# A weight transfer takes every other field or tile, in rows of 512 bytes

## The chip, the cores and the metric

The program runs on the 8 cores of one Trainium2 chip. Each core computes 128 of the 1024 rows of the batch and holds all weights; the cores do not talk to each other. The metric is the device time of the slowest core in microseconds.

## The reference

Each of 1024 samples looks up 39 embedding rows of 16 numbers. Three layers of a compressed interaction network follow, all in f32: each multiplies every field of the input with every channel of the layer before, for each of the 16 dimensions, and mixes the products with a weight. The sums over the 16 dimensions, with 16 dense inputs, go through a small MLP.

```python
e = jnp.stack([tbl_0[ids[:, 0]], ..., tbl_38[ids[:, 38]]], axis=1)   # 1024 x 39 x 16
x0 = xk = e
for W in (f0, f1, f2):          # 39*39 x 128, 128*39 x 128, 128*39 x 128
    z = jnp.einsum('bfd,bgd->bfgd', x0, xk).reshape(b, f * g, d)
    xk = jnp.einsum('bpd,pm->bmd', z, W)
    outs.append(xk)
h = jnp.concatenate([jnp.concatenate(outs, axis=1).sum(-1), dense_ctx], axis=1)
h = jnp.maximum(h @ W_top1 + b_top1, 0.0)
h = jnp.maximum(h @ W_top2 + b_top2, 0.0)
y = h @ W_top3
```

## The kernel before

A core's 128 samples are 16 chunks of 8 samples, and 8 samples times 16 dimensions are the 128 columns of a chunk. Chunks are grouped in 10 blocks: two of one chunk, six of two chunks, two of one chunk. Ids are turned to table rows on GpSimd (L451), which then gathers embeddings by indirect transfers (L401), three for block 0, three for block 1, five for each wide block.

The start, block 0. VectorE spreads each of the three gathers over columns (`spread_rows`, L638, writes e_x), TensorE places them (`place_cols`, L794), VectorE wraps the result (`wrap_cols`, L647 and L650, x_wrap), ScalarE copies it to x_cols (`move_cols`), TensorE rotates (L805, L807), ScalarE copies the base (`copy_base`). VectorE adds the swapped weights of layer 0 to w0 (L736), forms the products of fields (L620), and TensorE multiplies them with w0 (`layer0`, L828). ScalarE rounds the result to float32r (`m0_high`, m_hi), VectorE takes the rest (m_lo), and the products of layer 1 start: `inner_products`, three matmuls a unit (L848, L849, L852), w_hi with m_hi, w_lo with m_hi, w_hi with m_lo. From there on TensorE runs units to the end, with the work of the next block between them.

Weights. Layer 1's weight w1 (128 partitions x 39 fields x 128, f32) lands in w1_in, which shares its memory with g2 (the profile shows it as g). It comes in six pieces, fields 0 to 8, 8 to 16, 16 to 24, 24 to 32, 32 to 36 and 36 to 39 (W1_PIECES), each in two transfers on one semaphore. ScalarE rounds piece p to w_hi when both have landed (`w1_high`), and VectorE or, for the last two pieces, GpSimd subtracts to w_lo (`w1_low`, L722, L446). Layer 0's weight w0 (120 partitions x 7 tiles x 128) and its swapped partner come in two transfers each. In DRAM both have the same layout as in SBUF: one partition's fields lie behind each other.

All these transfers are issued by ScalarE, before it computes anything: w0, piece 0 of w1, the swapped w0, then pieces 1 to 5, sixteen issues in all (L319, L320, L314, L315). Behind them in ScalarE's order stand w1_high(0), move_cols(0), copy_base(0), w1_high(1), m0_high(0), w1_high(2), w1_high(3), then unit 0 and unit 1, and w1_high(4) and w1_high(5) behind unit 1. SyncE's queue carries ids, the identity and the mask first, then for blocks 2 on the stores of gathered rows to DRAM, four copies of each row of 64 B (`store_x`, L361), and the loads of x from there (`load_x`, L377 and L374), whose rows are as wide as the block, 512 B or 1024 B.

Of the kernel before, what the change touches and what calls it, by code (L numbers as in the profile page):

```python
# [46 lines left out]
L0 = 7  # L47
XP = F + 1
KR = SH * XP
# [133 lines left out]
def cin_tower(nc, a, out):  # L183
    with ExitStack() as ctx:
        def sb(name, shape, dt=F32):
            return ctx.enter_context(nc.sbuf_tensor(name, shape, dt))
# [4 lines left out]
        def sem(name):  # L191
            return ctx.enter_context(nc.semaphore(name))
# [35 lines left out]
        half = sb("half", [P, 2, M])  # L228
# [12 lines left out]
        w1_in = g2[:, 0:F]  # L241
# [22 lines left out]
        s_w0_in = sem("s_w0_in")  # L264
        s_masks = sem("s_masks")
        s_w1_in = [sem(f"s_w1_in{p}") for p in range(len(W1_PIECES))]
# [43 lines left out]

        def load_w1(eng, p):
            lo, hi = W1_PIECES[p]
            half = (lo + hi + 1) // 2
            eng.dma_start(w1_in[:, lo:half], a["w1"][:, lo:half]).then_inc(s_w1_in[p], 16)  # L314
            eng.dma_start(w1_in[:, half:hi], a["w1"][:, half:hi]).then_inc(s_w1_in[p], 16)  # L315

        def load_w0(eng, dst, src):
            half = L0 // 2
            eng.dma_start(dst[0:KR, 0:half], src[:, 0:half]).then_inc(s_w0_in, 16)  # L319
            eng.dma_start(dst[0:KR, half:L0], src[:, half:L0]).then_inc(s_w0_in, 16)  # L320

        def h1_bank(m):

# [157 lines left out]
        def _(act):  # L481
# [72 lines left out]

            act.wait_ge(s_ids_first, 16)
            load_w0(act, w0, a["w0"])
            load_w1(act, 0)
            load_w0(act, w0_swapped, a["w0_swapped"])
            for p in range(1, len(W1_PIECES)):
                load_w1(act, p)  # L560
# [466 lines left out]
```

## Time and profile before

| | us |
|---|---|
| median of three runs | 196.81 (195.96 to 198.5) |
| the profiled execution, whole | 196.15 |
| span of its slowest core, core 1 | 194.3 |
| spans of the eight cores | 190.4 to 194.3 |

The page of the profile belongs to core 1. Its first part gives TensorE 178.2 us of matmuls (92% of the span), VectorE 136.8, ScalarE 122.8 and GpSimd 139.4. Its second part cuts the span in 40 slices of 4.86 us; a digit is the busy share in tenths, and PEclk is the share of TensorE's clock that was granted. A queue's line has its packets, MB, and the share of the time of all 16 DMA engines; q10 is ScalarE's queue, q1 SyncE's, q0 GpSimd's. A row of the timeline has its start, its duration, the engine, the line, the operation, out<-in, and in brackets the idle time before it and what ended it; an engine with a q behind its name is issuing a transfer. A row of the chain has start, duration and what the chain went through. A row of a window has the busy time of TensorE's matmuls, its weight loads, VectorE, ScalarE and GpSimd, each with a count, then the granted clock, the DMA share and GB/s. The row of a line has the shortest, median and longest duration in ns; landing is the time from issue to the last byte's signal.

### The profile page before, as it was taken

To read this page: it belongs to the slowest core of one execution; us is meant where nothing else is said; L and a number is where in the kernel's file an instruction comes from. 1 tells how busy PE (TensorE), PEld (TensorE's weight loads), DVE (VectorE), ACT (ScalarE), POOL (GpSimd) and SP (SyncE) were. 2 spreads that over 40 slices of the span, in tenths; PEclk is the share of its full clock that TensorE was granted. 3 is DMA by queue.
4 is the path that set the end of the run, shared out by engine and by line. 5 is a ranking of instruction groups with operands and counts; after the bars stand their busy time and mean duration, and the time that the engine had idled before them with its cause. 6 is when DMAs were issued, how large, how long until landed. Compare 5 with 4: busy or idle time off the path is not lost.

```text
span 194.3 us, 3160 instructions; the slowest of 8 cores (190.4 to 194.3 us)
## 1 busy us (share of the span) xinstructions
PE 178.2 (92%) x884; PEld 144.4 (74%) x884; DVE 136.8 (70%) x382; ACT 122.8 (63%) x432; POOL 139.4 (72%) x128
## 2 busy tenths in 40 slices
PE   0926698999999999999999999999999999979995
PEld 0826587787778878877887787768878878868994
DVE  0119267697895997699689949994998798983012
ACT  0033176385875895798579767965896998872002
POOL 3777228899997799999999998998797398270000
PEclk9985559999999999999999999999999999999999
DMA  1998562264245103972393149532300000000000
GB/s 26 230 290 203 43 159 53 22 142 79 23 106 111 17 8 72 265 218 25 92 266 74 14 104 267 136 91 32 106 0 0 2 0 5 2 0 0 3 0 0
DMA packets 32086, 15.97 MB, mean 82 GB/s; under 512 B 20647, under 2 KB 29892, under 8 KB 32068
## 3 DMA queue, kind: packets, MB, share of 16 engines
q1 hardware_dynamic: 28456, 12.03, 27.2%
q10 hardware_dynamic: 2268, 3.42, 6.3%
q0 software_dynamic: 1344, 0.32, 2.9%
q8 instruction: 7, 0.11, 0.2%
q14 instruction: 11, 0.09, 0.2%
HBM read 14.64 MB, written 1.12 MB: 81 GB/s over the span
## 4 chain that ended last, share of the span: by engine, by line
PE 84%; DMA 4%; issue 4%; another core or an unknown queue 3%; DVE 2%; ACT 1%; POOL 1%; DVEq 0%; ACTq 0%
PE u_ps L848 21%; PE u_ps L849 19%; PE u_ps L852 19%; PE m_ps L828 12%; PE g_ps_low L877 5%; PE g_ps_low L867 3%; DMA emb<-in_tables,at_row 3%; PE u_ps L882 1%; DMA ids<-in_ids 1%; PE m_ps L817 1%; DVE z L620 1%; PE m_ps L882 1%; POOL emb L401 1%; PE m_ps L794 1%
## 5 line engine op out<-in xcount | busy, mean ns | idle before, releaser
L483 ACT ACTIVATE prod<-u_ps,x_cols 128x128 f32<-128x128 f32 x300 | 85.9, 379 | 29.6 <-PE u_ps L852 24.4
L679 DVE SCALAR_TENSOR_TENSOR acc_v<-u_ps,x_cols,acc_v 128x128 f32<-128x128 f32 x284 | 78.1, 339 | 18.3 <-issue 18.1
L848 PE MATMUL u_ps<-w_hi,m_hi 128*128 128x512 f32 (+1 forms) x160 | 70.0, 438 | 2.8 <-ACT m_hi L483 1.7
L424 POOL TENSOR_TENSOR acc_p<-acc_p,prod 128x512 f32<-128x512 f32 (+1 forms) x50 | 63.4, 1269 | 12.1 <-DVE prod L687 4.0
L849 PE MATMUL u_ps<-w_lo,m_hi 128*128 128x512 f32 (+1 forms) x160 | 63.0, 393 | 0.0
L852 PE MATMUL u_ps<-w_hi,m_lo 128*128 128x512 f32 (+1 forms) x160 | 62.9, 393 | 0.0
L401 POOL DMA_INDIRECT emb<-in_tables,at_row x42 | 47.4, 1129 | 8.4 <-issue 4.8
L848 PEld LDWEIGHTS u_ps<-w_hi,m_hi 128*128 128x128 f32 x160 | 30.4, 190 | 13.1 <-DVE acc_v L679 3.5
L852 PEld LDWEIGHTS u_ps<-w_hi,m_lo 128*128 128x128 f32 x160 | 30.4, 190 | 6.6
L849 PEld LDWEIGHTS u_ps<-w_lo,m_hi 128*128 128x128 f32 x160 | 30.6, 191 | 5.0
L828 PE MATMUL m_ps<-z,w 120*128 120x256 f32 (+1 forms) x140 | 30.5, 352 | 0.7 <-issue 0.7
L828 PEld LDWEIGHTS m_ps<-z,w 120*128 120x128 f32 x140 | 25.0, 203 | 4.8 <-issue 1.1
L620 DVE TENSOR_TENSOR z<-x_rot 120x768 f32<-120x768 f32 (+3 forms) x24 | 21.4, 924 | 0.0
L424 POOL TENSOR_TENSOR acc_p<-prod 128x512 f32<-128x512 f32 x10 | 13.0, 1297 | 3.6 <-ACT prod L483 3.6
L483 ACT ACTIVATE acc_v<-u_ps,x_cols 128x128 f32<-128x128 f32 x40 | 11.5, 384 | 1.0 <-PE u_ps L852 0.6
L483 ACT ACTIVATE x_diag<-x_cols,mask 128x78 f32<-128x78 f32 (+1 forms) x40 | 11.3, 425 | 0.0
L909 PE MATMUL u_ps<-ident 128*128 128x128 f32 x22 | 5.3, 428 | 4.9 <-DMA ident<-in_ident 4.9
L483 ACT ACT_TABLE_LOAD x1 | 1.3, 1283 | 12.7 <-issue 12.7
L483 ACT ACTIVATE m_hi<-m_ps 128x256 fp32r<-128x256 f32 (+1 forms) x10 | 3.5, 346 | 9.2 <-remote 6.0
L877 PE MATMUL g_ps_low<-g,w 128*128 128x128 f32 x78 | 9.0, 276 | 0.0
L877 PEld LDWEIGHTS g_ps_low<-g,w 128*128 128x128 f32 x78 | 8.8, 192 | 0.1
L909 PEld LDWEIGHTS u_ps<-ident 128*128 128x128 f32 x22 | 4.9, 331 | 4.9 <-DMA ident<-in_ident 4.9
(73 smaller groups left out, 135.2 us busy)
## 6 DMA issues: line engine op xcount, KB each, us to landing
x_rot<-x_block SPq DMA_DIRECT2D x6, 480.0 KB, 7.9
x_rot<-x_block SPq DMA_DIRECT2D x6, 360.0 KB
g<-in_w ACTq DMA_DIRECT2D x8, 256.0 KB
w<-in_w SPq DMA_DIRECT2D x4, 512.0 KB
x_block<-emb SPq DMA_DIRECT2D x24, 32.0 KB
wt<-in_wt SPq DMA_DIRECT2D x1, 768.0 KB
x_rot<-x_block SPq DMA_DIRECT2D x6, 120.0 KB
emb<-in_tables,at_row POOLq DMA_INDIRECT x42, 3.3
```

Source lines behind the costliest of these rows:

```text
L401: nc.gpsimd.indirect_dma_start(emb[0:n, col, :], None, a["tables"], bass.IndirectOffsetOnAxis(ap=at_row[0:n, col:col + 1], axis=0)).then_i ...
L424: nc.gpsimd.tensor_tensor(acc_p[:, slot, 0:n], before, prod[:, POOLED.index(u) % PR, 0:n], ALU.add)\
L483: return nc.scalar.activation(dst, src, ACT.Copy, **kw)
L620: nc.vector.tensor_tensor(z[0:n, k0:k1, 0:w], shifted, base.broadcast_to([n, k1 - k0, w]), ALU.mult)\
L679: nc.vector.scalar_tensor_tensor(acc, u_ps[:, i % UR, M * f:M * (f + 1)], x_cols[:, c, FU * g + f:FU * g + f + 1], acc, ALU.mult, ALU.add)\
L828: last = nc.tensor.matmul(m0_ps[:, 0:w], w0[0:KR, k], z[0:KR, k, 0:w], start=(k == 0), stop=(k == L0 - 1))
L848: nc.tensor.matmul(bank, m_hi, w_hi, start=True, stop=False)
L849: nc.tensor.matmul(bank, m_hi, w_lo, start=False, stop=False)
L852: nc.tensor.matmul(bank, m_lo, w_hi, start=False, stop=True).then_inc(s_u, 1)
L867: last = nc.tensor.matmul(g_ps[j][:, n * k:n * (k + 1)], m1[on, c], x_diag[on, c].rearrange("p f r -> p (f r)"), start=True, stop=True)
L877: last = nc.tensor.matmul(g_ps[0][:, 0:ROWS], w2[:, f], g2[:, f], start=(f == 0), stop=(f == F - 1))
L909: nc.tensor.matmul(bank, ident[:], numbers, start=True, stop=True)
```

## The change

`load_w1` and `load_w0` still issue two transfers each, on the same queue, at the same place, with the same semaphores. Before, the first took the lower half of the fields (or tiles) of a piece and the second the upper half; now the first takes the even ones and the second the odd ones. A partition's part of a transfer, one run of up to 4 x 512 = 2048 B before, becomes up to four runs of 512 B, in DRAM and in SBUF.

```diff
--- before.py
+++ after.py
@@ -310,14 +310,12 @@
 
         def load_w1(eng, p):
             lo, hi = W1_PIECES[p]
-            half = (lo + hi + 1) // 2
-            eng.dma_start(w1_in[:, lo:half], a["w1"][:, lo:half]).then_inc(s_w1_in[p], 16)
-            eng.dma_start(w1_in[:, half:hi], a["w1"][:, half:hi]).then_inc(s_w1_in[p], 16)
+            eng.dma_start(w1_in[:, lo:hi:2], a["w1"][:, lo:hi:2]).then_inc(s_w1_in[p], 16)
+            eng.dma_start(w1_in[:, lo + 1:hi:2], a["w1"][:, lo + 1:hi:2]).then_inc(s_w1_in[p], 16)
 
         def load_w0(eng, dst, src):
-            half = L0 // 2
-            eng.dma_start(dst[0:KR, 0:half], src[:, 0:half]).then_inc(s_w0_in, 16)
-            eng.dma_start(dst[0:KR, half:L0], src[:, half:L0]).then_inc(s_w0_in, 16)
+            eng.dma_start(dst[0:KR, 0:L0:2], src[:, 0:L0:2]).then_inc(s_w0_in, 16)
+            eng.dma_start(dst[0:KR, 1:L0:2], src[:, 1:L0:2]).then_inc(s_w0_in, 16)
 
         def h1_bank(m):
```

## Rows read from the trace of the kernel before

**Rows 1.** Cores: span us and mean granted TensorE clock.
```profile
core 1: 194.3 us, clock 0.956
...
core 6: 193.7 us, clock 0.956
```

**Rows 2.** Page, core 1: two lines by slices, one queue.
```profile
PEclk9985559999999999999999999999999999999999
DMA  1998562264245103972393149532300000000000
...
q10 hardware_dynamic: 2268, 3.42, 6.3%
```

**Rows 3.** Chain of waits, core 1, first 40 us: start us, us, what.
```profile
5.02 5.97 DMA emb<-in_tables,at_row
...
17.44 5.96 another core or an unknown queue
```

**Rows 4.** Timeline, core 1, ScalarE (ACT) and its queue (ACTq).
```profile
3.03 0.60 ACTq L319 DMA_DIRECT2D w<-in_w  x1
...
6.40 0.88 ACTq L315 DMA_DIRECT2D g<-in_w  x1
...
12.09 0.60 ACTq L315 DMA_DIRECT2D g<-in_w  x1
12.71 1.28 ACT L483 ACT_TABLE_LOAD   x1 [12.71 <-issue]
14.01 1.06 ACT L483 ACTIVATE w_hi<-g 128x1024 fp32r<-128x1024 f32 x1
15.39 0.20 ACT L483 ACTIVATE x_cols<-m_ps 128x39 f32<-128x39 f32 x1 [0.32 <-DVE x_wrap L647]
...
16.39 1.05 ACT L483 ACTIVATE w_hi<-g 128x1024 fp32r<-128x1024 f32 x1
23.42 0.28 ACT L483 ACTIVATE m_hi<-m_ps 128x128 fp32r<-128x128 f32 x1 [5.98 <-remote]
...
27.04 1.03 ACT L483 ACTIVATE w_hi<-g 128x512 fp32r<-128x512 f32 x2
```

**Rows 5.** Core 6: timeline of VectorE and ScalarE, then line L401.
```profile
13.60 0.29 DVE L638 TENSOR_TENSOR e_x<-emb,row_sel 104x128 f32<-104x128 f32 x1 [4.06 <-DMA emb<-in_tables,at_row]
...
15.81 0.20 ACT L483 ACTIVATE x_cols<-m_ps 128x39 f32<-128x39 f32 x1 [1.02 <-DVE x_wrap L647]
...
DMA to landing us min/median/max: 2.2/4.0/8.6
```

**Rows 6.** Windows, core 1: busy by engine, clock, DMA share, GB/s.
```profile
6.40:12.70 6.30, 3.54 (x17) 3.15 (x16) 0.29 (x1) 0.00 (x0) 5.02 (x6) 1.00 0.94 247
136.00:139.00 3.00, 3.00 (x15) 2.50 (x14) 2.87 (x10) 2.34 (x10) 1.95 (x2) 1.00 0.56 161
```

**Rows 7.** Timeline, core 1, VectorE: the sum of w0 and its swap.
```profile
16.65 1.08 DVE L736 TENSOR_TENSOR w<-w,prod 120x896 f32<-120x896 f32 x1
```

**Rows 8.** Timeline, TensorE, core 1 (three rows), then core 6 (two rows).
```profile
18.35 3.33 PE L828 MATMUL m_ps<-z,w 120*128 120x128 f32 x14 [0.68 <-issue]
...
23.75 0.79 PE L848 MATMUL u_ps<-w_hi,m_hi 128*128 128x512 f32 x1 [1.65 <-ACT m_hi L483]
...
30.25 0.48 PE L848 MATMUL u_ps<-w_hi,m_hi 128*128 128x512 f32 x1
...
22.47 0.79 PE L848 MATMUL u_ps<-w_hi,m_hi 128*128 128x512 f32 x1
...
26.63 0.48 PE L848 MATMUL u_ps<-w_hi,m_hi 128*128 128x512 f32 x1
```

**Rows 9.** SyncE: line L361 on core 1, timeline of core 1, timeline of core 4.
```profile
L361 SPq DMA_DIRECT2D x_block<-emb x36: 300/372/762, 17.6 to 133.4; - x36
...
17.60 2.94 SPq L361 DMA_DIRECT2D x_block<-emb  x5
...
92.46 1.57 SPq L361 DMA_DIRECT2D x_block<-emb  x1
```

## The prediction

> **What bounds the kernel now.** I read the cores first: core 1 is the slowest, 194.3 us, core 6 follows with 193.7 us [rows 1]. The page's chain of waits and its slices come next. TensorE is busy for 92% of the span (first part of the page), so from about 24 us on the kernel is one stream of matmuls, and the transfers that the change touches are all over by then: the DMA engines are full in slices 2 to 4 and queue 10, ScalarE's, moved 3.42 MB in 2268 packets [rows 2]. That makes the start the only place where the change can act directly: whatever moves the first product of layer 1 moves the end by as much.
>
> The chain of the start on core 1 goes through a gather that takes 5.97 us, then through ScalarE, then 5.96 us of "unknown", and then m0_high [rows 3]. ScalarE's own queue shows what stands in order [rows 4]: sixteen DMA issues from 3.03 to 12.69 us, the table load until 13.99, w1_high(0) from 14.01 to 15.07, and only then move_cols(0) at 15.39, which waited 0.32 us for VectorE's x_wrap. On core 6 the wait is longer: the second spread stood 4.06 us for its gather, and ScalarE stood 1.02 us for x_wrap ahead of x_cols at 15.81 [rows 5].
>
> So two chains meet at x_cols: ScalarE's (issues, table load, w1_high) and the gathers' (landing, spread, place, wrap). They are 0.3 us apart on core 1 and 1.0 us on core 6, with the gathers last.
>
> **What the change does to the transfers.** It keeps sixteen issues and all bytes. Before, a partition's part of a transfer is one run of 1.5 or 2 KB (shorter in the last two pieces); after, it is three or four runs of 512 B. Rows of data: before 2 x 120 x 2 for w0 and its swap, 12 x 128 for w1, 2016 in all, and with up to 16 completion packets for each of the 16 transfers about the 2268 of the profile [rows 2]. After: 2 x 120 x 7 + 128 x 39 = 6672, and with the same 252 others about 6920. No other queue, and no compute instruction, changes.
>
> **Rate of the loads.** Before, the stretch from 6.4 to 12.7 us moves 247 GB/s at a DMA share of 0.94 [rows 6]. Rows of 512 B stand in the trace once, in the load of x for a narrow block: 161 GB/s at a share of 0.56 [rows 6]. That is the low bound (nothing says that the engines were short of work there); scaled to a full share it is 161 / 0.56 = 288 GB/s, the high bound. Queue 10 starts at about 4.5 us. At 161 GB/s its last byte would land at 4.5 + 3.42 / 0.161 = 25.7 us, at 247 GB/s at 18.3. I take 247, since the 288 that the engines could give lies above what the loads get now. Is even the low bound hidden? The bytes in order are w0 0.43 MB, w1 piece 0 0.52, the swapped w0 0.43, piece 1 0.52, pieces 2 and 3 0.52 each, pieces 4 and 5 together 0.46. At 161 GB/s piece 0 is there at 10.4 us (wanted at 14.01), the swapped w0 at 13.1 (wanted by the addition at 16.65 [rows 7]), piece 1 at 16.4 (wanted at 16.39, and behind it in ScalarE's queue is only m0_high, at 21.7 at the earliest, when layer 0 is done [rows 8]), pieces 2 and 3 at 19.6 and 22.8 (wanted behind m0_high at 23.42), pieces 4 and 5 at 24.4 and 25.7 (wanted at 27.04 [rows 4]). So this term is 0, and the cover is 1.3 us thick at its thinnest; without it each microsecond late is one on the path.
>
> The trace has 86 ns a packet on queue 10 (6.3% of 16 x 194.3 us over 2268 [rows 2]). The Trainium skill (DMA: Bandwidth & Descriptors, Why small descriptors are slow) gives each packet 3 cycles beside one for every 32 B. By that, an estimate, 2 KB in 512 B rows cost 4 x 19 / 67 = 1.13 times as much, and the 13.8 us of loads become 15.6. No run here shows it yet, and it would still be hidden.
>
> **The gathers.** They run on the same 16 engines from GpSimd's queue. On core 6 one lands 2.2 us after its issue at best and 8.6 at worst, and the second gather, spread at 13.60, is one of the late ones: the same gather on core 1 was issued at 5.02 [rows 3, 5]. A gather is small: a packet or two on each engine. It waits for the rows ahead of it, so rows a quarter as long should let it in sooner. Bounds: nothing gained, to the whole 8.6 - 2.2 = 6.4 us. I take about half, 3 us. Which share is right hardly matters: with x_wrap only 0.32 us (core 1) and 1.02 us (core 6) behind ScalarE, the rest of the gain meets ScalarE's own chain. What is late next is w1_high(0), which ends at 15.07 on core 1.
>
> **The issues on ScalarE.** This term decides. The nine issues from 6.40 to 12.69 us take 0.70 us each; the seven before, with the engines still free, about 0.48 [rows 4]. Does handing over 512 rows cost more than 128? SyncE's stores have 512 rows each: median 0.37 us, and five of them go out in 2.94 us [rows 9]. So with free engines there is no extra cost. With full engines one such store took 1.57 us (core 4) [rows 9]. Low end: 0.70 each, as now, +0. High end: 1.57 each, 9 x 0.87 = +7.8 us. I take +0, as the queue and the moment are the same as in the rows of 0.70, and the median store is cheaper still.
>
> **Sum.** Core 1: x_cols from 15.39 to 15.07, -0.3; core 6: -1.0; loads 0; issues 0. The slowest core carries -0.3: 194.3 - 0.3 = 194.0, and with the 1.85 us around the span (196.15 - 194.3) 195.85. The profiled execution lies 0.66 below the median of 196.81, so on the median's footing 196.5 us. That is no change that can be told: about 2% (3.9 us) is what a measurement of this kernel can resolve.
>
> **Rivals.**
> *The issues get longer (slower).* Place: ScalarE's queue between 6.4 and 12.7 us. For it: the 1.57 us store, and that ScalarE's issues did rise from a mean of 0.48 to up to 0.88 us when the engines filled up [rows 4]. Against it: the medians above. Price: at 1.04 us each (+0.34 x 9 = +3.1), less the 0.3, 196.8 + 2.8 = 199.6; at 1.57, 196.8 + 7.5 = 204.3. It decides from +0.03 us an issue on (then ScalarE is as late as x_wrap is now), and crosses 2% at 0.70 + (3.9 + 0.3) / 9 = 1.17 us each. A rule of the Trainium skill speaks for it: by Perfetto Trace Analysis (What "DMA-bound" means), the slices of DMA instructions on an issuing engine are the generation of descriptors, and large descriptors are what helps. Four times the descriptors would by this rule lengthen every issue; the medians of the stores do not agree, the single store of 1.57 us does.
>
> *The clock of TensorE or the stall ahead of m0_high moves (faster).* TensorE idles between the first and the second gather and is then at the 1.2 GHz level in slices 4 to 6 [rows 2]. Core 1 needs 30.25 - 23.75 = 6.5 us from its first unit to its fourth, core 6, whose unit is back at 0.48 us sooner, 26.63 - 22.47 = 4.2 [rows 8]. An earlier return on core 1 gives 2.3 us; if the 1.7 us go too by which its m0_high (23.42) comes later than the end of layer 0 (21.68) [rows 4, 8], it is 4.0: 192.8. With the clock alone 194.2. Against it: nothing in the change fills TensorE's idle time, since rotate_x still waits for x_cols.
>
> *The gathers gain nothing (same).* If an engine serves a whole transfer of ScalarE's queue before it turns to a gather, the bytes ahead of the gather are those of now; x_wrap stays and the time is 196.8. If each such turn gets 1.13 to 1.5 times longer with them, the worst gather is 1 to 4 us later; the third gather binds, and the time is up to 199.
>
> **Chances.** The forecast, 0 to 1 us gained: 0.54. Issues longer: 0.22, with 0.10 beyond 2%. Gathers as now or later: 0.14, with 0.02 beyond 2%. Clock or stall: 0.10, with 0.05 beyond 2%. So faster 0.05, slower 0.12, same 0.83. Range: below 194.2 lies half of the last rival, above 200.5 about a third of the first; I give 194.0 to 200.5. The forecast's own range is 195.5 to 197.5.
>
> **What would show it.** Queue 10 with about 6920 packets and the same 3.42 MB. The last of ScalarE's issues: at 12.1 us the forecast holds, at 15 or later the slower rival. The second spread of a gather well ahead of 13.1 us, and x_cols with no wait for x_wrap. w1_high(1) directly behind copy_base, w1_high(4) at its old distance from unit 1. TensorE's clock back at 2.4 GHz earlier or later than at 30 us on the slowest core. The forecast is wrong if ScalarE's table load moves by more than a microsecond, or if the third gather still stands behind the loads.

## The result, and the profile after

The kernel after takes 198.48 us in the median of 22 runs (196.93 to 199.54), the kernel before, on the same chip, 197.29 us (195.26 to 218.26). The ratio is 1.008, 95% interval 1.0052 to 1.0109: 0.8% slower, 1.6 us of 197. The forecast was no change (196.5 us, 0.3 us gained); the time lies inside the range, but the direction is not the one forecast. Some executions of any program on all 8 cores are disturbed, one die running at a lower clock, or lie over 1.5% above the kernel's fastest; the medians include these, the ratios and the spans of several runs quoted below leave them out.

The profiled execution took 198.74 us, its span 196.9 us on core 1. The first lines are from the page of after, then from the view of the cores.

```profile
span 196.9 us, 3160 instructions; the slowest of 8 cores (194.4 to 196.9 us)
...
DMA  2799570255136101993197259532400000000000
...
q10 hardware_dynamic: 6924, 3.42, 7.4%
...
PE 84%; ACTq 7%; DVE 4%; issue 2%; DMA 1%; ACT 1%; DVEq 0%
...
L481 ACT ACT_TABLE_LOAD x1 | 1.3, 1283 | 17.4 <-issue 17.4
```

```profile
core 0: 194.4 us, clock 0.965
core 1: 196.9 us, clock 1.000
...
core 5: 196.5 us, clock 0.948
...
core 7: 194.9 us, clock 0.965
```

A core for which the profile holds no record of the clock shows 1.000. Core 1 is one: its matmuls of 128x512 run at the lower level (1.2 GHz) until about 32 us, as TensorE's timeline of core 1 of after shows, so the 1.00 in its windows says nothing either.

```profile
30.35 0.63 PE L846 MATMUL u_ps<-w_hi,m_hi 128*128 128x512 f32 x1
...
33.37 0.40 PE L846 MATMUL u_ps<-w_hi,m_hi 128*128 128x512 f32 x1
```

Queue 10 has 6924 packets and the same 3.42 MB [rows 2]. Its packets took 7.4% of the 16 engines' time instead of 6.3%: 0.074 x 16 x 196.9 / 6924 = 34 ns a packet where it was 86. The chain that ended last had 0% for ScalarE's queue before; now ACTq holds 7% of it. And the slowest core moved less than the others: the fastest core of the profile before had 190.4 us [rows 1], the fastest of after has 194.4.

The timeline of ScalarE and its queue, core 1 of after, answers to [rows 4]. Line numbers are two lower than before.

```profile
4.99 0.55 ACTq L317 DMA_DIRECT2D prod<-in_w_swapped  x1
5.57 0.62 ACTq L318 DMA_DIRECT2D prod<-in_w_swapped  x1
6.22 0.61 ACTq L313 DMA_DIRECT2D g<-in_w  x1
6.86 3.09 ACTq L314 DMA_DIRECT2D g<-in_w  x1
9.98 1.08 ACTq L313 DMA_DIRECT2D g<-in_w  x1
11.09 1.44 ACTq L314 DMA_DIRECT2D g<-in_w  x1
12.56 1.10 ACTq L313 DMA_DIRECT2D g<-in_w  x1
13.69 1.15 ACTq L314 DMA_DIRECT2D g<-in_w  x1
14.87 0.98 ACTq L313 DMA_DIRECT2D g<-in_w  x1
15.87 0.49 ACTq L314 DMA_DIRECT2D g<-in_w  x1
16.39 0.49 ACTq L313 DMA_DIRECT2D g<-in_w  x1
16.91 0.49 ACTq L314 DMA_DIRECT2D g<-in_w  x1
17.43 1.28 ACT L481 ACT_TABLE_LOAD   x1 [17.43 <-issue]
18.72 1.06 ACT L481 ACTIVATE w_hi<-g 128x1024 fp32r<-128x1024 f32 x1
19.68 0.18 ACT L481 ACTIVATE x_cols<-m_ps 128x39 f32<-128x39 f32 x1
...
26.02 0.28 ACT L481 ACTIVATE m_hi<-m_ps 128x128 fp32r<-128x128 f32 x1 [4.30 <-PE m_ps L826]
```

This is where the time goes. On this core the first seven issues are about as short as before. The eighth takes 3.09 us, the next four 1.08 to 1.44, one 0.98, and only the last three are back at 0.49. On the other cores, the first issue apart, those of 0.8 us and more begin with the fifth to seventh, and the last three take 0.49 us again. The last nine together run from 6.86 to 17.40 us, 1.17 us each where the forecast had 0.70. The table load moves from 12.71 to 17.43 us, x_cols from 15.39 to 19.68, with no wait for x_wrap any more. On all eight cores the table load comes at 16.9 to 17.4 us (before 12.2 to 12.7) and x_cols at 19.2 to 19.7 (before 14.8 to 15.8).

The gathers, in VectorE's timeline of core 1 of after:

```profile
9.22 0.29 DVE L636 TENSOR_TENSOR e_x<-emb,row_sel 104x128 f32<-104x128 f32 x1 [3.12 <-DMA emb<-in_tables,at_row]
13.07 0.29 DVE L636 TENSOR_TENSOR e_x<-emb,row_sel 104x128 f32<-104x128 f32 x1 [3.56 <-DMA emb<-in_tables,at_row]
15.06 0.32 DVE L636 TENSOR_TENSOR e_x<-emb,row_sel 104x128 f32<-104x128 f32 x1 [1.70 <-DMA emb<-in_tables,at_row]
16.08 0.32 DVE L645 COPY x_wrap<-m_ps 128x156 f32<-128x156 f32 x1 [0.69 <-PE m_ps L792]
```

On this core they land no sooner than before, but x_wrap is done at 16.4 us and then waits 3.3 us for ScalarE's turn. The windows of core 1 of after, the first of which is the stretch of [rows 6]:

```profile
6.40:12.70 6.30, 3.91 (x20) 3.81 (x18) 0.29 (x1) 0.00 (x0) 4.91 (x7) 1.00 0.89 191
12.70:18.50 5.80, 1.21 (x4) 1.00 (x4) 1.21 (x4) 1.07 (x1) 4.66 (x5) 1.00 1.11 248
```

191 GB/s instead of 247 in that stretch, so the loads are slower too. Queue 10's last packet ends at 20.2 to 20.5 us on the cores (before 17.9 to 18.7), and nothing waits for it.

### The profile page after: what moved, and what is told of

Read it like the earlier page. It is cut to its first block, busy times and chain, and to the rows that moved or that the text cites. A ratio compares the mean times of both kernels' runs of the same rounds, so it can differ in the third digit from the quotient of the medians.

```text
span 196.9 us, 3160 instructions; the slowest of 8 cores (194.4 to 196.9 us)
## 1 busy us (share of the span) xinstructions
PE 177.8 (90%) x884; PEld 144.3 (73%) x884; DVE 136.9 (70%) x382; ACT 122.7 (62%) x432; POOL 138.4 (70%) x128
## 3 DMA queue, kind: packets, MB, share of 16 engines
q10 hardware_dynamic: 6924, 3.42, 7.4%
## 4 chain that ended last, share of the span: by engine, by line
PE 84%; ACTq 7%; DVE 4%; issue 2%; DMA 1%; ACT 1%; DVEq 0%
PE u_ps L846 21%; PE u_ps L850 18%; PE u_ps L847 18%; PE m_ps L826 13%; PE g_ps_low L875 5%; ACTq L314 4%; PE g_ps_low L865 3%; ACTq L313 2%; PE u_ps L880 1%; DVE z L618 1%; DVE w_lo L720 1%; DMA ids<-in_ids 1%; PE m_ps L815 1%; PE u_ps L907 1%; DVE acc_v L677 1%
## 5 line engine op out<-in xcount | busy, mean ns | idle before, releaser
L677 DVE SCALAR_TENSOR_TENSOR acc_v<-u_ps,x_cols,acc_v 128x128 f32<-128x128 f32 x284 | 78.0, 339 | 18.2 <-issue 17.9
L422 POOL TENSOR_TENSOR acc_p<-acc_p,prod 128x512 f32<-128x512 f32 (+1 forms) x50 | 63.4, 1268 | 12.2 <-DVE prod L685 5.2
L399 POOL DMA_INDIRECT emb<-in_tables,at_row x42 | 46.5, 1106 | 8.4 <-issue 4.3
L422 POOL TENSOR_TENSOR acc_p<-prod 128x512 f32<-128x512 f32 x10 | 12.9, 1294 | 3.6 <-ACT prod L481 3.6
L481 ACT ACT_TABLE_LOAD x1 | 1.3, 1283 | 17.4 <-issue 17.4
L444 POOL TENSOR_TENSOR w_lo<-g,w_hi 128x512 fp32r<-128x512 f32 (+1 forms) x2 | 2.6, 1340 | 10.7 <-ACT w_hi L481 10.7
```

The source lines that it names most:

```text
L399: nc.gpsimd.indirect_dma_start(emb[0:n, col, :], None, a["tables"], bass.IndirectOffsetOnAxis(ap=at_row[0:n, col:col + 1], axis=0)).then_i ...
L422: nc.gpsimd.tensor_tensor(acc_p[:, slot, 0:n], before, prod[:, POOLED.index(u) % PR, 0:n], ALU.add)\
L481: return nc.scalar.activation(dst, src, ACT.Copy, **kw)
L677: nc.vector.scalar_tensor_tensor(acc, u_ps[:, i % UR, M * f:M * (f + 1)], x_cols[:, c, FU * g + f:FU * g + f + 1], acc, ALU.mult, ALU.add)\
```

## The experiments

Spans are given for the typical core (the median over all cores and all runs counted) and for the slowest (the mean over these runs). The experiments ran on three chips. On the first, before stood at 191.6 and 194.7 us beside the runs with w1 alone, w0 alone, pairs and late ScalarE, and at 191.6 and 194.6 beside those with issues moved to SyncE, late stores and the early table. On the second it stood at 192.2 and 194.3 (pairs again, late stores and gathers, pairs with late stores), and the third has a section of its own. After, in the 22 runs of the result, had 194.7 and 196.5: beside before on the first chip the typical core lost 3.1 us, the slowest some 1.8. That difference became the second question.

### Which of the transfers, and is it ScalarE's lateness

**w1 alone.** Only `load_w1` as after; `load_w0` as before.

```diff
-            half = (lo + hi + 1) // 2
-            eng.dma_start(w1_in[:, lo:half], a["w1"][:, lo:half]).then_inc(s_w1_in[p], 16)
-            eng.dma_start(w1_in[:, half:hi], a["w1"][:, half:hi]).then_inc(s_w1_in[p], 16)
+            eng.dma_start(w1_in[:, lo:hi:2], a["w1"][:, lo:hi:2]).then_inc(s_w1_in[p], 16)
+            eng.dma_start(w1_in[:, lo + 1:hi:2], a["w1"][:, lo + 1:hi:2]).then_inc(s_w1_in[p], 16)
```

> Only w1 is moved in 512 B rows, w0 and its swap as before: 5472 rows of data on ScalarE's queue instead of 6672. Theory (ScalarE is held at an issue while the queue has more than about 1800 rows not yet moved): the backlog still builds up, ScalarE's table load starts at 15.5 to 17 us instead of 12.7, and the time is 1.005 to 1.009 of the kernel before. Rival (the strided w0, read by 120 partitions, is what costs): table load at 12.7, ratio 1.00.

Measured: ratio 1.0098 (1.0061 to 1.0136), table load at 16.0 to 16.8 us, typical core 194.3. Core 1's issues of this kernel:

```profile
6.50 0.84 ACTq L314 DMA_DIRECT2D g<-in_w  x1
7.37 2.17 ACTq L313 DMA_DIRECT2D g<-in_w  x1
9.56 1.44 ACTq L314 DMA_DIRECT2D g<-in_w  x1
11.03 2.20 ACTq L313 DMA_DIRECT2D g<-in_w  x1
```

The long issues come one transfer later than in after, in which w0 had already handed over its share of rows.

**w0 alone.** Only `load_w0` as after.

```diff
-            eng.dma_start(dst[0:KR, 0:half], src[:, 0:half]).then_inc(s_w0_in, 16)
-            eng.dma_start(dst[0:KR, half:L0], src[:, half:L0]).then_inc(s_w0_in, 16)
+            eng.dma_start(dst[0:KR, 0:L0:2], src[:, 0:L0:2]).then_inc(s_w0_in, 16)
+            eng.dma_start(dst[0:KR, 1:L0:2], src[:, 1:L0:2]).then_inc(s_w0_in, 16)
```

> Only w0 and its swap are moved in 512 B rows, w1 as before: 3216 rows of data. Theory: the backlog stays under 1800 rows, issues stay at 0.4 to 0.7 us, table load at 12.7 to 13.3 us, ratio 0.998 to 1.003. Rival (w0 is the cost): table load at 14 us or later, ratio above 1.004.

Measured: ratio 1.0015 (0.9963 to 1.0067), longest issue 1.10 us on core 1, table load at 12.3 to 12.9 us. So w1 makes the loss.

**Pairs of fields.** The four pieces of eight fields go as every other pair of fields, in rows of 1 KB; the rest as before.

```diff
+            if (hi - lo) == 8:
+                dst, src = (t[:, lo:hi].rearrange("p (q h) m -> p q (h m)", h=2) for t in (w1_in, a["w1"]))
+                eng.dma_start(dst[:, 0:4:2], src[:, 0:4:2]).then_inc(s_w1_in[p], 16)
+                eng.dma_start(dst[:, 1:4:2], src[:, 1:4:2]).then_inc(s_w1_in[p], 16)
```

> The four wide pieces of w1 take every other pair of fields, so their rows are 1 KB: 256 rows an issue, 3040 rows of data in all; w0 and the last two pieces as before. Theory: twice the rows of before, but under the backlog that holds ScalarE; table load at 12.7 to 13.5 us, gathers no later than before, ratio 0.995 to 1.003. Rival (any stride costs, or an issue's cost grows evenly with its rows, +0.3 us for each of eight issues): table load at 15 us, ratio above 1.004.

Measured: 0.9878 (0.981 to 0.9947), but from only four runs. The same kernel on the second chip:

> The same kernel as the run with pairs of fields (w1 pieces of 8 fields as every other pair, 1 KB rows; all else as before), for a trace and an interval of its own. If 1 KB rows are a gain: ratio 0.985 to 0.995 again, issues of 0.5 to 1.1 us, table load at 12.6 to 13.5 us, x_cols as before. If the first interval was luck: ratio 0.996 to 1.003.

Measured: 1.0034 (0.9977 to 1.0091), issues of 0.45 to 0.89 us on core 1, table load at 12.7 to 13.5 us, x_cols at 15.0 to 15.8. The gain was not there. The first interval came from four runs on another chip, so it is not confirmed, and nothing is built on it. Rows of 1 KB are no loss and no gain, although they too are strided and double the number of rows of the wide pieces. So it isn't the stride alone that costs.

**Before, with ScalarE made late.** Four copies of 128x1024 (result unused) ahead of w1_high(0); all transfers as before.

```diff
+            act.wait_ge(s_ident, 16)
+            for n in range(4):
+                if n > 0:
+                    act.wait_ge(s_fill, n)
+                copy(scratch[:], ident[:].unsqueeze(1).broadcast_to([P, 8, P])).then_inc(s_fill, 1)
             w1_high(0)
```

> The kernel before, with four copies of 128x1024 (about 1.06 us each) on ScalarE ahead of w1_high(0), their result unused: the transfers are untouched, only x_cols comes 4.3 us later, as in the changed kernel. If ScalarE's lateness is all that the change does, its time is that of the changed kernel, 1.005 to 1.011, though x_cols is late by 4.3 us (2.2%). If a late x_cols costs its full 4.3 us and something else in the changed kernel won 3 us back (earlier gathers, a calmer DMA), the ratio is 1.018 to 1.022.

Measured: ratio 1.0061 (1.0025 to 1.0096), x_cols at 18.3 to 20.1 us, typical core 194.6, slowest 196.6. With the old rows and a late ScalarE the kernel has after's spans, 194.7 and 196.5. The lateness alone is enough, and it too costs the typical core 3.0 us and the slowest 1.9.

### Where the hold sits

**After, its later pieces issued by SyncE.**

```diff
+            sp.wait_ge(s_w1_in[0], 32)
+            for p in range(2, len(W1_PIECES)):
+                load_w1(sp, p)
             store_x(ONCHIP)
...
-            for p in range(1, len(W1_PIECES)):
-                load_w1(act, p)
+            load_w1(act, 1)
```

> The kernel after, with the pieces 2 to 5 of the layer-1 weights issued by SyncE (once piece 0 has landed) instead of by ScalarE; the same transfers with the same 512 B rows. Theory (what is lost is ScalarE held in its DMA issues): ScalarE has 8 issues left instead of 16, its table load comes at 9 to 12 us (after: 17.4), x_cols at 14.5 to 16 us bound by the gathers (after: 19.2 to 19.7), first unit at 21.5 to 23.5 us; ratio 0.990 to 1.003, since the slowest core can meet the early stall again that it met before. Rival (the smaller rows slow the landings themselves and these bound the start): first unit stays at 25.8 to 26.4 us, ratio 1.005 to 1.010.

Measured: ratio 1.0005 (0.996 to 1.0049), table load at 9.2 to 10.1 us, x_cols at 14.3 to 16.5. The 0.8% are back with the same 512 B rows. The hold moved with the rows, as SyncE's queue on core 1 shows:

```profile
11.57 0.51 SPq L314 DMA_DIRECT2D g<-in_w  x1
12.12 0.50 SPq L313 DMA_DIRECT2D g<-in_w  x1
12.67 0.51 SPq L314 DMA_DIRECT2D g<-in_w  x1
13.22 1.66 SPq L313 DMA_DIRECT2D g<-in_w  x1
14.93 0.69 SPq L314 DMA_DIRECT2D g<-in_w  x1
```

Counting the rows that a queue's issues had handed over (the shape of each, with its completions) less the packets of that queue that the trace shows as finished orders all of these. It is worked out from the trace, not shown in a view. Core 1 of after: some 2360 rows are outstanding when the 3.09 us issue starts and some 1800 when it ends; the next four issues end with 1730 to 1810, and the three issues of 0.49 us start with 1470 to 1550. SyncE's queue above: some 2090 at 13.22 us, 1820 when the 1.66 us are over. On core 1 before never has more than some 1200, the kernel with pairs 1780. Over all cores of after (here and on the third chip), of w1 alone, of after with the early table and of after with the traffic held back, no issue of 512 rows took a microsecond or more with fewer than 1650 outstanding at its start, and those that did ended with 1630 to 2360. The edge is not sharp: core 1 of after has an issue of 0.61 us that starts with some 1990 outstanding. So an issue of 512 rows costs about 0.5 us on a queue with up to some 1600 rows under way; somewhere between that and 2360 the engine is held in its issue while the queue drains, and the pace is that of the DMA engines. In after that is about 512 + 16 rows in 1.2 us. What it is that fills up, the trace does not show.

**Before, the same move.** Before's rows, pieces 2 to 5 issued by SyncE, edit as above.

> The kernel before, with the pieces 2 to 5 of the layer-1 weights issued by SyncE (once piece 0 has landed) instead of by ScalarE; rows as before. Theory (before, ScalarE's issues end at 12.7 us and x_cols waits for the gathers almost as long): table load at 9 to 10 us, x_cols within 0.6 us of before on each core (14.8 to 15.8), ratio 0.993 to 1.003. Rival (the issues of before already held the start back): x_cols over 1 us sooner, ratio under 0.993.

Measured: 1.0002 (0.9957 to 1.0047), table load at 6.9 to 7.3 us and x_cols at 15.1 to 15.7. A ScalarE free 5 us sooner brings nothing, since the gathers bind x_cols. This confirms the prediction's reading that the two chains meet there.

**After, the function table loaded early.** One copy of 128x1 between the sixth and the seventh issue.

```diff
             load_w0(act, w0_swapped, a["w0_swapped"])
+            copy(probe[:], ids[:, 0, 0:1])
```

> The kernel after, with one copy of 128x1 elements by ScalarE (result unused) between its sixth and seventh DMA issue, so that its function table loads there (1.28 us) and not behind the last issue. Theory (from the seventh issue on ScalarE is held until rows of its queue have drained, so that the table load costs nothing there): the last issue ends at 17.2 to 17.6 us as in after, w_hi starts at once, x_cols at 18.2 to 18.5 us (after: 19.2 to 19.7), ratio to before 1.000 to 1.005, 0.6 per cent under after. Rival (each issue has a fixed price for its rows): the last issue ends 1.3 us later, at 18.7, and x_cols stays at 19.2 to 19.7, ratio 1.005 to 1.010.

The timeline of core 1, then the clock line of the page:

```profile
5.70 0.96 ACTq L319 DMA_DIRECT2D prod<-in_w_swapped  x1
6.70 1.28 ACT L482 ACT_TABLE_LOAD   x1 [6.70 <-issue]
6.76 0.78 ACTq L314 DMA_DIRECT2D g<-in_w  x1
7.57 2.12 ACTq L315 DMA_DIRECT2D g<-in_w  x1
...
15.97 0.49 ACTq L315 DMA_DIRECT2D g<-in_w  x1
16.51 1.06 ACT L482 ACTIVATE w_hi<-g 128x1024 fp32r<-128x1024 f32 x1 [8.31 <-issue]
17.47 0.19 ACT L482 ACTIVATE x_cols<-m_ps 128x39 f32<-128x39 f32 x1
```

```profile
PEclk9985559999999999999999999999999999995899
```

The start behaved as the first theory had it, and better: the table load runs beside the issues and x_cols comes at 17.0 to 18.6 us. The typical core gained 1.8 us over after (192.9). Yet the ratio is 1.013 (1.0068 to 1.0192), from five runs, and the slowest core stands at 197.1. In the profiled run that core, 1, has TensorE at the lower level (1.2 GHz, granted clock 0.5) until 30.0 us and again from 176.8 to 183.6. The ratio is a miss for the theory: a start that is 2 us sooner did not make the slowest core sooner. What sets the slowest core is thus not the start alone.

### Why the slowest core loses less than the typical one

On core 1 of before ScalarE stood 5.98 us ahead of m_hi with layer 0 long done [rows 4, 8]; on four other cores of before the wait is 4.28. After has no such stall on any core (4.21 to 4.30). In before itself three cores have it (5.72 to 5.98 us). Runs that start early have it again, most on one or two cores: 6.21 us on one core of after with SyncE's issues, and on core 5 of before with SyncE's issues these two rows, first VectorE, then ScalarE:

```profile
21.93 0.75 DVE L622 TENSOR_TENSOR z<-g_ps_high,base_sb 120x384 f32<-120x384 f32 x2 [3.75 <-remote]
```

```profile
24.65 0.28 ACT L486 ACTIVATE m_hi<-m_ps 128x128 fp32r<-128x128 f32 x1 [7.23 <-PE m_ps L830]
```

VectorE stands 3.75 us, though TensorE's last product that it reads was there at 17.6 us. The stretch in which this happens, 18 to 23 us, is that of SyncE's first stores of x and of the later gathers.

The stall is only one of two things that set the slowest core. The other is when TensorE's clock is at the lower level. Cores 0 and 5 of after both start their first unit at 25.89 us, and their spans are 194.4 and 196.5 us. The same window of both, core 0 first (granted clock 0.90, then 0.50):

```profile
27.00:30.00 3.00, 3.00 (x19) 2.59 (x18) 1.72 (x4) 3.00 (x9) 0.51 (x1) 0.90 0.87 172
```

```profile
27.00:30.00 3.00, 3.00 (x12) 2.61 (x11) 1.30 (x3) 2.72 (x8) 0.12 (x1) 0.50 0.78 185
```

From the first unit to the end, cores 0, 2, 6 and 7 of after take 168.5 to 168.9 us, core 4, at the lower level again from 177.6 to 181.0 us, 169.7, and cores 1, 3 and 5, at the lower level until 31 to 32 us, 170.6. In before it is 168.3 to 168.8 on cores 3, 4, 5 and 7 and 170.6 to 171.3 on cores 1, 2 and 6. Core 6 of before has no stall and still 193.7 us, with the lower level again from 173.8 to 180.6 us; core 3 has a wait of 5.72 us and 192.3. Without its 1.7 us core 1 would have ended at 192.6 us, an estimate, and core 6 would be the slowest: in this execution the stall is worth about 0.6 us of the slowest core. Over many runs it shows as the distance of the slowest core from the typical one: 3.1 us in before, 1.8 to 2.0 us in after, with w1 alone and with a late ScalarE.

**Before, the stores of x held back.**

```diff
+            sp.wait_ge(s_m0_hi, 1)
             store_x(ONCHIP)
```

> The kernel before, with SyncE's first stores of x (block 2, 2,500 packets of 64 B at 17.6 to 20.5 us) held until ScalarE has written m_hi of block 0 (about 23.5 us); nothing else. Theory (some core of before stalls by 1.5 to 2 us in the chain ahead of the first unit because these stores and the gathers fill the DMA engines there, and a late chain passes it by): no core has a wait of over 4.5 us ahead of m_hi, slowest core 192 to 193.5 us, ratio 0.983 to 0.992. Rival (the stall is of something else, such as the code of the engines or the gathers): waits of 5.7 to 6 us ahead of m_hi stay on two to four cores, ratio 0.997 to 1.003.

Measured: ratio 0.9961 (0.991 to 1.0012), slowest core 193.9. Seven cores have 4.27 to 4.41 us ahead of m_hi, core 7 has 5.54. Inconclusive: fewer stalls, but one is left where no store ran, and core 7 is not the slowest of its execution (191.7 us; core 6, with a wait of 4.41, has 193.0).

**Before, the stores and the gathers of block 3 held back.**

```diff
+            sp.wait_ge(s_m0_hi, 1)
             store_x(ONCHIP)
...
+                if n == GATHER0[ONCHIP + 1]:
+                    pool.wait_ge(s_m0_hi, 1)
                 gather(*todo.pop(0))
```

> The kernel before, with SyncE's first stores of x and GpSimd's gathers from the twelfth on (those of block 3) both held until ScalarE has written m_hi of block 0, so that from about 18.5 to 22 us the DMA engines carry only the rest of the weights and two gathers. Theory (the stalls ahead of the first unit come from traffic on the DMA engines, of the gathers too, since with the stores alone held one core still had one): no wait ahead of m_hi over 4.6 us on any core, slowest core 192 to 193.5 us, ratio 0.983 to 0.993. Rival (the stall has nothing to do with traffic and comes at an hour, 20 to 23 us, that a late chain passes by): waits of 5 to 7 us on one to four cores, ratio 0.995 to 1.003.

Measured: 194.93 us against 197.04, ratio 0.9893 (0.9848 to 0.9937), slowest core 193.1, typical core 191.2. Seven cores wait 4.27 to 4.33 us ahead of m_hi, core 1 waits 5.04. The window of 18.5 to 22 us on core 1, first of this kernel, then of before:

```profile
18.50:22.00 3.50, 3.10 (x14) 2.81 (x14) 1.89 (x3) 0.00 (x0) 0.00 (x0) 1.00 0.00 0
```

```profile
18.50:22.00 3.50, 3.50 (x16) 3.30 (x16) 1.49 (x3) 0.00 (x0) 2.04 (x2) 0.50 0.80 51
```

With the DMA engines empty there (share 0.00 for 0.80) no core of 11 runs is over 195 us, where before has one in every fifth run. On this chip this is the fastest version of the study. Its slowest core stands 1.9 us above the typical one, as in the late starts. After's slowest core is 196.5 - 193.1 = 3.4 us later, about what the typical core loses, but that is across chips. The 1.00 in the first row is again that of a stretch without a clock record: the first unit of this core, at 22.70 us, still has matmuls of 0.79 and 0.63 us, the lower level.

**Pairs with the stores held back** (the two edits above together).

> Pairs of fields (1 KB rows) together with SyncE's first stores of x held until m_hi of block 0. If both help by themselves: ratio 0.980 to 0.992, slowest core 192 to 193.5 us. If neither does: 0.995 to 1.002.

Measured: 1.0047 (0.9994 to 1.01), with a wait of 6.25 us on core 3. With the gathers still running, holding the stores back is no gain.

### A chip with less clock

The last six runs were on the third chip, on which the kernel before takes 202.4 to 202.5 us. A window in the middle of its runs, here core 0 of after, 80 to 130 us:

```profile
80.00:130.00 50.00, 47.96 (x211) 37.94 (x210) 41.70 (x107) 35.69 (x128) 42.66 (x38) 0.91 0.57 141
```

TensorE is granted 0.91 of its clock there; in the profile of before, core 1 has 1.00 in this stretch.

> The kernel after itself, beside its variants on the same chip. On a chip as those of the earlier runs: ratio to before 1.004 to 1.011, slowest core 196 to 197 us. On a chip that grants TensorE less clock for long stretches, as the one of the last two runs (before 202.4 us there): 1.008 to 1.02.

Measured: 206.44 against 202.52, ratio 1.0207 (1.0138 to 1.0276). Typical core 200.6 against 196.9, slowest 204.8 against 200.6. The start is the one known from the other chips (table load at 16.0 to 17.4 us, no stall). Here the slowest core pays 4.2 us, all of the lateness. The loss comes from four runs and its interval spans 2%, so it is clearly above the 0.8% of the result, but not shown to be over 2%.

After with the stores and gathers held back ran here twice:

> The kernel after, with SyncE's first stores of x and the gathers from the twelfth on held until m_hi of block 0, as in the run that did this to the kernel before and won 1.1 per cent there. Theory (after starts every core some 4 us late and so past the traffic; it has no stall left that the holding back could remove): the typical core stays at 194 to 195 us, the slowest at 195.5 to 197, ratio to before 1.003 to 1.010. Rival (the traffic costs later work too, on any kernel, and holding it back gains 1 per cent here as well): ratio 0.994 to 1.000.

> The kernel after with the first stores of x and the gathers from the twelfth on held until m_hi of block 0: the run of this kernel that fell on the chip with the lower clock, once more, now beside after. Theory (after has no stall that holding back can remove): ratio to after 0.997 to 1.003. Rival (the traffic costs any kernel): 0.987 to 0.993 of after.

Measured: 1.0209 (1.0133 to 1.0285), then 1.0214 (1.0136 to 1.0292), the same as after itself, from four runs each, and above the 1.003 to 1.010 that the first expectation gave. (The profiled execution of the first took 945 us, with matmuls of 1.8 us in the mean; nothing is read from it.)

After with SyncE's issues and the traffic held back, twice too:

> The kernel after with its 512 B rows, the pieces 2 to 5 of the layer-1 weights issued by SyncE once piece 0 has landed, and then the stores of x and the gathers from the twelfth on held until m_hi of block 0. Theory (what after lost lay in ScalarE's issues, and the stall that an early start meets again lies in the traffic): x_cols at 14.3 to 16.5 us, no wait ahead of m_hi over 5.1 us, typical core 190.5 to 191.5, slowest 192 to 193.5 us, ratio 0.982 to 0.992. Rival (512 B rows cost something else, such as the traffic of the weights themselves): slowest core 194 to 196, ratio 0.996 to 1.003.

> The kernel after with pieces 2 to 5 issued by SyncE and the traffic held back, once more. Theory: on a chip whose clock is not held down, slowest core 192 to 193.5 us, ratio to before 0.982 to 0.992, the same as the held-back traffic gives with the rows of before (below). Rival (512 B rows cost something of their own): over 0.995.

Measured: 0.9995 (0.9954 to 1.0037), then 1.0011 (0.9966 to 1.0056). In the second, x_cols is there at 14.4 to 16.0 us. The gain of about 1% that the first expected, and the second for a chip with full clock, did not come. But after's rows with the issues moved off ScalarE cost nothing on this chip either, and holding the traffic back changed nothing in after here: the 2.1% lay in the issues.

Before with the traffic held back, once more:

> The kernel before with the traffic held back (0.989 the first time), once more beside the others. Theory: 0.984 to 0.993. If the first interval was luck, as with the pairs of fields: 0.996 to 1.003.

Measured: 0.9999 (0.9946 to 1.0053). The 1.1% are not to be had here. Whether the first interval stands on its own chip is therefore not settled by a repeat; on this chip something else sets the slowest core, and the lower clock in the middle of the kernel is the candidate that the rows show.

## Why the prediction was wrong

- **Packets and bytes: right.** 6924 against about 6920, 3.42 MB.
- **Rate of the loads: too fast, and hidden as said.** It took 247 GB/s and 18.3 us for the last byte; the stretch shows 191 GB/s, inside the bounds of 161 and 288, and the end is at 20.2 to 20.5 us. In that stretch the engines run at a share of 0.89. By the Trainium skill (DMA: Bandwidth & Descriptors, Why small descriptors are slow) the estimate was 1.13 times the time; queue 10's packets took 7.4 x 196.9 / (6.3 x 194.3) = 1.19 times as long, so the trace nearly agrees.
- **The gathers: the 3 us were not there, and did not matter.** The second gather is spread at 11.2 to 13.4 us on the cores (before 12.4 to 13.6), in the median 0.9 us sooner, the third at 13.2 to 15.1 (before 13.3 to 14.4), in the median not sooner. The rival of gathers that gain nothing described them better. The reading that the gathers bind as soon as ScalarE is free was right.
- **The issues on ScalarE: the step that failed.** "I take +0, as the queue and the moment are the same as in the rows of 0.70." They measured 1.17 us each over the last nine, and the eighth began 0.46 us later than before: 9 x 0.47 + 0.46 = 4.7 us, which is the table load's 17.43 - 12.71. It was named as the term that decides, with 1.57 as its upper end, and given the lower end. The evidence chosen, SyncE's stores at 0.37 us for 512 rows, was taken where the queue was empty: five of them hand over 2640 rows in all, of which some 860 have drained when the last is out. What decides isn't the rows of an issue but how many the queue still holds, and the prediction never added these up. Rows of 512 B raise the most that are outstanding on core 1 from some 1200 to 2360. The one row of 1.57 us on core 4 may have been the sign.
- **The rival had the place and the direction, not the whole mechanism, and the price of the slowest core wrong.** Its rule, four times the descriptors lengthen every issue, does not fit: issues of 512 rows take 0.49 to 0.52 us at the start, and those of 256 rows 0.49 at the end. At 1.17 us each it was to cross 2%. The loss was 2.1%, with an interval on both sides of 2%, on the chip with less clock, and 0.8% in the result. The sum moved the slowest core by the whole of ScalarE's lateness, although that core carried the stall of 1.7 us ahead of m_hi, which the prediction had read and priced as a possible gain only. A late start passes the stretch of the stall, and the slowest core lost 1.8 us where the typical one lost 3.1. (The prices of the prediction's other rival, the clock and the stall, start from two different sums, 196.8 - 4.0 and 196.5 - 2.3.)
- **How far the give-back is shown.** Shown: lateness alone, with the old rows, gives the same spans as after; no stall ahead of m_hi where x_cols comes at 18.2 us or later on all cores (with the early table, x_cols at 17.0 to 18.6, one core waits 5.46 us); stalls again in early starts; and, on a chip with full clock, a slowest core of 193.1 us with the traffic gone. Shown too: that the stall is not all, since a core without it stands at 193.7 us in before, its clock at the lower level from 173.8 to 180.6 us. Not shown: by what path traffic on the DMA engines stops an engine whose inputs are ready. The trace has no instruction packet between 0 and 29 us on the cores looked at, and the stall of 0.76 us left on one core with the engines empty speaks for a further cause. The run meant to show on a chip with full clock that after has no stall to lose fell on the one without, so that stays open too. When the clock is at the lower level differs from core to core and run to run; why it comes back later on some cores with the same start stays open.

## What to carry to other kernels

Before making a transfer's rows shorter, add up the rows that its queue will hold, all issues less what has drained, and not only the bytes or the cost of one issue: here, somewhere between 1600 and 2360 rows, the issuing engine came to stand still, and whatever it computes next is late by the drain. If short rows can't be avoided, let an engine issue them that has nothing to compute; the Trainium skill (Perfetto Trace Analysis, DMA Optimizations) says that balancing transfers over the engines that can issue them may help where the issuing is the bottleneck, and here it took back the whole loss within the noise. And a time that is the maximum over eight cores hides part of a loss that a typical core shows in full: read both, and on more than one chip.

## What the runs showed of the hardware

- An issue of 512 rows takes 0.49 to 0.52 us while few rows are outstanding on its queue (core 1 of after, up to 1400), and 3.09 us when some 2360 are. SyncE's queue is held in the same way (1.66 us with some 2090). The Trainium skill (DMA: Bandwidth & Descriptors, Anatomy of one DMA) says of transfers issued through GpSimd that many descriptors can be emitted before the added cost shows; on the two queues here that is so only up to the amounts above.
- ScalarE's table load runs beside its own DMA issues: it starts at 6.70 and takes 1.28 us while an issue goes out at 6.76.
- Queue 10's packets, nearly all of 512 B, take 34 ns in the mean in after, against 86 ns for those of mostly 2 KB before.
- Two cores of one execution with the same start (first unit at 25.89 us) end 2.1 us apart, by a granted clock of 0.90 and 0.50 at 27 to 30 us.
- The same two kernels differ by 0.8% in the result and by 2.1% (1.4 to 2.8%, from four runs) on another chip, on which TensorE is granted 0.91 of its clock in mid-kernel.
